# A transformer tail cut into blocks of 512 tokens, with the last denominators partly summed by TensorE

## The chip, the cores and the metric

The kernel runs on one core of a Trainium2 chip. TensorE multiplies matrices, VectorE, ScalarE and GpSimd work on elements (the profile calls them PE, DVE, ACT and POOL), and SP issues DMAs. The metric is the device time of one execution in microseconds (us); the median of three runs is given. Each engine works through its own list of instructions in order, and waits on semaphores where another engine's result is needed.

## The reference

The input x has 2048 tokens with 128 features, in float32. Four layers follow, each as x = x + f(layernorm(x)): windowed attention with 16 heads, a routed LoRA layer, full attention, and a gated network. The change concerns the last two:

```python
def _L1_attn_ref(x, ln_gamma, ln_beta, Wq, Wk, Wv, Wo):   # 16 heads of 64
    xn = layer_norm(x, ln_gamma, ln_beta)
    q, k, v = heads(xn @ Wq), heads(xn @ Wk), heads(xn @ Wv)
    att = einsum('bhid,bhjd->bhij', q, k) / 8 + alibi_bias
    p = softmax(att)
    return merge(einsum('bhij,bhjd->bhid', p, v)) @ Wo

def _L1_ffn_ref(x, w_gate, w_up, w_down):                 # int weights times 1/127, 384 hidden
    h = silu(x @ wg.T) * (x @ wu.T)
    return h @ wd.T

x = x + _L1_attn_ref(_layernorm(x), ...)
x = x + _L1_ffn_ref(_layernorm(x), ...)
```

## The kernel before, in words

Tokens are held in 16 tiles of 128; four tiles make a block of 512. x stays in SBUF in row layout (tokens on partitions), and every product needs the transposed layout (features on partitions), so blocks are transposed on TensorE. For accuracy, the transposed activations are split into a high and a low float16 part (xT_hi by ScalarE, xT_lo by VectorE).

The third layer is the main loop and takes most of the time. It has 32 units: eight pairs of heads times four query blocks of 512 (unit u works on query block u % 4). A unit goes through 16 key tiles, two for each value of K (k = K % 8 is the place inside the unit). For each key tile TensorE computes biases and scores in PSUM banks 0 to 3, ScalarE takes the exponential of both heads into an SBUF slot of PS (L865), and TensorE multiplies it with the values into bank 4 (PV, lines 676 and 678). Banks 5 to 7 rotate among all other products of the loop. These are called items and are numbered ahead of time by `numbers()`: maxima of future units ("max", L565 on TensorE, L1093 on VectorE), projections for the next pair of heads, "mrow", "den" (the softmax denominators of the previous unit), and "out" (its product with the output weights). `side_item(K)` says which item belongs to which K.

The denominators are column sums of the exponentials over all 16 key tiles. VectorE adds the first four tiles (L1141, in 16 pieces), GpSimd adds the other twelve one after another into accP (L1279, L1283) and then VectorE's part (L1272); a product with ones on TensorE (L603) sums over partitions. For units 0 to 30 the row of denominators travels by DMA through a small reciprocal (L1149), and GpSimd normalises (L1292) behind its sixth addition of the next unit. The last unit has no next one: VectorE takes the reciprocal of the full 128x512 tile (L1177) and multiplies (L1180). "out" gives the attention output of a block, transposed, and VectorE adds it up over the pairs of heads in `wide` (L1130).

Behind the loop, the order before the change is: den and out of the last unit; 16 transposes of `wide` (L712) and four additions to x (L1185); `norm(4)`, one layer norm over all 16 tiles (VectorE L916 to L933, ScalarE L742 and L744); 16 transposes (L411); copies to xT_hi (L891) and xT_lo (L1197). Then come four rounds of the gated network: three pairs of gate and up products (L727, L728) into two bank pairs used in turn, silu on ScalarE (L896), the product hid on VectorE (L1202), and the down products of the previous block (L1307) with the last residual (L1316). Each block of the output is stored as it gets ready (L400). The integer weights are loaded by SP after the first of the 16 transposes (L394, L395) and cast by VectorE (L1193) behind `norm(4)`.

Of the kernel before, what the change touches and what calls it, by code (L numbers as in the profile page):

```python
# [60 lines left out]
NORM_OF = (0, 1, 3, 4)  # L61
# [32 lines left out]
def side_item(K):  # L94

    u, k = divmod(K, 8)
    n, qb = divmod(u, NQ)
    if k == 2:
        return ("den", u - 1) if u else None
    if k == 7:  # L100
        return ("out", u - 1) if u else None
    if k == 6:
        return ("mrow", u + 1) if u + 1 < NU else None
    if (qb, k) in NEXT_PAIR and n + 1 < NP:
        kind, c = NEXT_PAIR[(qb, k)]
        return (kind, n + 1, c)
    return None
# [14 lines left out]
def numbers():  # L122
# [9 lines left out]
    order += [("den", NU - 1), ("out", NU - 1)]  # L132
# [5 lines left out]
MXB = 3  # L138

# [23 lines left out]
def build(nc, io):  # L163
    ctx = ExitStack()
    with ctx:
# [107 lines left out]
        wgi = arena[:, 0:HID].bitcast(I32)  # L273
        wui = arena[:, HID:2 * HID].bitcast(I32)
        wdi = arena[:, 2 * HID:3 * HID].bitcast(I32)
        wg = A16[:, 4096:4096 + HID]
        wu = A16[:, 4096 + HID:4096 + 2 * HID]
        wd = arena[:, 2560:2560 + HID].rearrange("p (k d) -> p k d", k=NH)
# [35 lines left out]
        yt_mm, x3_s = sem("yt_mm"), sem("x3_s")  # L314
# [20 lines left out]
        def _(sp):  # L335
# [49 lines left out]
            for u in range(1, NU):  # L385
                n, qb = divmod(u, NQ)
                if qb == 1 and 1 <= n < NP - 1:
                    sp.wait_ge(qk_done, NQ * NT * n)
                    load_tables(n + 1)
                rows_of(u - 1)  # L390

            sp.wait_ge(yt_mm, 1)
            for dst, name in ((wgi, "w_gate"), (wui, "w_up")):
                sp.dma_start(dst, io[name]).then_inc(wcv, 16)  # L394
            sp.dma_start(wdi.rearrange("p (k d) -> p k d", k=NH),  # L395
                         io["w_down"].rearrange("(k p) d -> p k d", p=P)).then_inc(wcv, 16)
# [8 lines left out]
        def _(pe):  # L405
# [163 lines left out]
            def item(it_):  # L569
# [28 lines left out]
                elif kind == "den":  # L598
                    u = it_[1]
                    pe.wait_ge(sum_pool, NADD * (u + 1))  # L600
                    await_bank(pe, g)
                    for h in range(2):
                        last = nc.tensor.matmul(bank[HALVES[h], :], ones1[:, :], accP[:, u % 2, h, :],  # L603
                                                start=True, stop=True)
# [100 lines left out]
            u = NU - 1  # L705
            item(("den", u))
            item(("out", u))
            await_item(pe, NUMBER[("out", u)])
            for c in range(4):
                for j in range(4):  # L710
                    tt = 4 * c + j
                    last = nc.tensor.transpose(ps[:, c, j * P:(j + 1) * P], wide[:, tt * P:(tt + 1) * P], ident[:, :])  # L712
                last.then_inc(yt_mm, 1)


            transposes(3, xn)
            pe.wait_ge(w_split, 5)
            for c in range(4):
                pe.wait_ge(tr_ev, 12 + c + 1)
                cols = slice(W0 + 512 * c, W0 + 512 * c + 512)  # L720
                for k in range(NH):
# [3 lines left out]
                    for i, w in enumerate((wg, wu)):  # L725
                        o = ps[:, 4 + 2 * (u % 2) + i, :]
                        nc.tensor.matmul(o, w[:, k * P:(k + 1) * P], xT_hi[:, cols], start=True, stop=False)  # L727
                        last = nc.tensor.matmul(o, w[:, k * P:(k + 1) * P], xT_lo[:, cols], start=False, stop=True)  # L728
                    last.then_inc(gu_mm, 1)
                if c:  # L730
                    down(pe, nc, c - 1, ps, hid, wd, h_s, dn_mm)
            down(pe, nc, 3, ps, hid, wd, h_s, dn_mm)
# [3 lines left out]
        def _(act):  # L736
# [141 lines left out]
            for K in range(NS // 2):  # L878
# [4 lines left out]
                if K and K % 8 == 0:  # L883
                    evacuate(K // 8 - 1)
            evacuate(NU - 1)


            norm(4)
            for c in range(4):
                act.wait_ge(tr, 12 + c + 1)  # L890
                nc.scalar.copy(xT_hi[:, W0 + 512 * c:W0 + 512 * c + 512], ps[:, c, :]).then_inc(hi_ev, 1)  # L891
            for u in range(4 * NH):
                act.wait_ge(gu_mm, u + 1)
                if u >= 2:
                    act.wait_ge(h_s, u - 1)
                nc.scalar.activation(silu[:, u % 2, :], ps[:, 4 + 2 * (u % 2), :], ACT.Silu,  # L896
                                     scale=WSCALE).then_inc(silu_s, 1)
# [3 lines left out]
        def _(dve):  # L901
# [195 lines left out]

            def maxima_done(u):
# [10 lines left out]
            def item(it_):  # L1109
# [4 lines left out]
                if kind in ("k", "q"):  # L1114
# [7 lines left out]
                                                   op1=ALU.subtract).then_inc(mx_free[g % MXB], 1)  # L1122
                elif kind == "out":
# [49 lines left out]
            u = NU - 1  # L1173
            g = NUMBER[("den", u)]
            dve.wait_ge(o_done, u)
            dve.wait_ge(mx_full, g + 1)
            nc.vector.reciprocal(rec_b[:, :], ps[:, 5 + g % MXB, :]).then_inc(mx_free[g % MXB], 1)  # L1177
            dve.wait_ge(pv_evac, NU)
            await_item(dve, g)
            nc.vector.tensor_tensor(o_nrm[:, :], o_raw[:, :], rec_b[:, :], ALU.mult).then_inc(o_done, 1)  # L1180
            item(("out", u))
            for c in range(4):
                dve.wait_ge(yt_mm, c + 1)
                xs = x[:, 4 * c:4 * c + 4, :].rearrange("p t d -> p (t d)")
                last = nc.vector.tensor_tensor(xs, ps[:, c, :], xs, ALU.add)  # L1185
            link(last)


            dve.wait_ge(pv_done, NS)
            norm(4, x[:, :, :], xn)  # L1190
            dve.wait_ge(wcv, 48)
            for dst, src in ((wg, wgi), (wu, wui), (wd.rearrange("p k d -> p (k d)"), wdi)):
                nc.vector.tensor_copy(dst, src).then_inc(w_split, 1)  # L1193
            for c in range(4):
                dve.wait_ge(hi_ev, 8 + c + 1)
# [259 lines left out]
```

## Time and profile before

| | us |
|---|---|
| median of three runs | 1574.65 |
| all three | 1574.22, 1574.65, 1577.40 |
| the profiled execution | 1576.98 |
| its span, first to last instruction | 1575.2 |

| engine | busy us | share of the span |
|---|---|---|
| TensorE | 1393.4 | 88% |
| VectorE | 1256.2 | 80% |
| GpSimd | 1062.7 | 67% |
| ScalarE | 739.8 | 47% |

The span is cut into 40 slices on the page, of 39.4 us each. The shares are averages over stages with different limits: in the main loop TensorE has hardly a gap, behind it (the last 64 us) every engine waits most of the time. Matmuls are pipelined, so two rows can overlap.

### The profile page before, as it was taken

To read this page: it belongs to the slowest core of one execution; us is meant where nothing else is said; L and a number is where in the kernel's file an instruction comes from. 1 tells how busy PE (TensorE), PEld (TensorE's weight loads), DVE (VectorE), ACT (ScalarE), POOL (GpSimd) and SP (SyncE) were. 2 spreads that over 40 slices of the span, in tenths; PEclk is the share of its full clock that TensorE was granted. 3 is DMA by queue.
4 is the path that set the end of the run, shared out by engine and by line. 5 is a ranking of instruction groups with operands and counts; after the bars stand their busy time and mean duration, and the time that the engine had idled before them with its cause. 6 is when DMAs were issued, how large, how long until landed. Compare 5 with 4: busy or idle time off the path is not lost.

```text
span 1575.2 us, 31832 instructions
## 1 busy us (share of the span) xinstructions
PE 1393.4 (88%) x11944; PEld 599.0 (38%) x11944; DVE 1256.2 (80%) x3199; ACT 739.8 (47%) x1026; POOL 1062.7 (67%) x526
## 2 busy tenths in 40 slices
PE   3577732699999999999999999999999999999956
PEld 2466632233333333333333333333333333333324
DVE  7888877688888888878887888888888888888525
ACT  4322322255545555555455455545555554545513
POOL 5466520047787778777777887788778877888850
PEclk9677876589999999999999999999999999999978
DMA  3000010000000000000000000000000000000000
GB/s 102 2 0 0 0 54 0 1 1 8 8 8 17 8 9 8 16 9 8 8 17 8 9 8 17 9 15 12 13 8 8 17 8 8 8 8 8 11 20 27
DMA packets 37527, 20.04 MB, mean 13 GB/s; under 512 B 27280, under 2 KB 32400, under 8 KB 37264
## 3 DMA queue, kind: packets, MB, share of 16 engines
q1 hardware_dynamic: 37392, 18.21, 4.6%
q8 instruction: 88, 1.44, 0.4%
q14 instruction: 47, 0.39, 0.1%
HBM read 16.89 MB, written 1.18 MB: 11 GB/s over the span
## 4 chain that ended last, share of the span: by engine, by line
PE 68%; DVE 10%; ACT 3%; POOL 3%; issue 3%; POOLq 0%; DVEq 0%
PE ps L676 24%; PE ps L565 8%; PE ps L658 6%; PE ps L652 6%; PE ps L655 6%; PE ps L635 5%; POOL accP L1283 3%; DVE junk L1093 3%; PE ps L581 2%; PE ps L603 2%; PE ps L610 2%; DVE arena L1141 2%; PE ps L590 2%; PE ps L664 2%; ACT big L865 1%
## 5 line engine op out<-in xcount | busy, mean ns | idle before, releaser
L1283 POOL TENSOR_TENSOR accP<-accP,big 128x1024 f32<-128x1024 f32 x320 | 754.7, 2358 | 96.0 <-ACT big L865 60.1
L1093 DVE CUSTOM_DVE_ANT_0 junk<-ps,dist 128x512 f16<-128x512 f32 x1024 | 664.7, 687 | 172.3 <-PE ps L565 172.0
L865 ACT ACTIVATE big<-ps 128x1024 f32<-128x1024 f32 x512 | 496.5, 1021 | 531.2 <-PE ps L658 386.5
L676 PE MATMUL ps<-big,arena 128*64 128x512 f32 x1024 | 485.1, 596 | 0.0
L678 PE MATMUL ps<-big,arena 128*64 128x512 f32 x1024 | 485.1, 596 | 0.0
L1141 DVE TENSOR_REDUCE arena<-big 128x64 f32<-128x256 f32 x512 | 278.0, 596 | 9.2 <-POOL accP L1272 9.2
L1279 POOL TENSOR_TENSOR accP<-big 128x1024 f32<-128x1024 f32 x32 | 75.5, 2360 | 258.8 <-ACT big L865 258.8
L565 PE MATMUL ps<-arena 64*128 64x512 f16 x1024 | 201.6, 389 | 24.5 <-DVE mx L1093 23.0
L676 PEld LDWEIGHTS ps<-big,arena 128*64 128x64 f32 x1024 | 130.7, 137 | 214.4 <-issue 157.1
L652 PE MATMUL ps<-arena 64*128 64x512 f16 x1024 | 194.9, 377 | 0.0
L658 PE MATMUL ps<-arena 64*128 64x512 f16 x1024 | 194.8, 377 | 0.0
L655 PE MATMUL ps<-arena 64*128 64x512 f16 x1024 | 194.8, 377 | 0.0
L678 PEld LDWEIGHTS ps<-big,arena 128*64 128x64 f32 x1024 | 130.6, 137 | 0.0
L635 PEld LDWEIGHTS ps<-arena,BK 32*128 32x128 f16 x1216 | 26.7, 91 | 206.9 <-issue 157.8
L635 PE MATMUL ps<-arena,BK 32*128 32x512 f16 (+3 forms) x1216 | 101.3, 350 | 0.0
L1234 POOL TENSOR_TENSOR big<-arena,big 128x512 f16<-128x512 f16 x64 | 74.8, 1190 | 32.8 <-PE ps L472 20.6
L565 PEld LDWEIGHTS ps<-arena 64*128 64x128 f16 x1024 | 51.2, 94 | 119.6 <-issue 83.2
L1093 DVE DVE_READ_ACCUMULATOR2_ANT mx<- 128x1 f32 x1024 | 85.6, 84 | 0.0
L1272 POOL TENSOR_TENSOR accP<-accP,arena 128x1024 f32<-128x1024 f32 x32 | 75.4, 2355 | 4.6
L411 PE MATMUL ps<-ident,wide 128*128 128x128 f32 x64 | 14.3, 416 | 69.0 <-DVE wide L933 69.0
L658 PEld LDWEIGHTS ps<-arena 64*128 64x128 f16 x1024 | 50.0, 94 | 60.9 <-issue 0.5
L1119 DVE SCALAR_TENSOR_TENSOR arena<-ps,arena 128x512 f16<-128x512 f32 x64 | 44.3, 692 | 36.0 <-ACT arena L828 27.5
(171 smaller groups left out, 1728.2 us busy)
## 6 DMA issues: line engine op xcount, KB each, us to landing
rec_b<-rec_row SPq DMA_DIRECT2D x62, 128.0 KB, 2.9
BK<-in_bk SPq DMA_DIRECT2D x32, 52.0 KB
big<-in_w SPq DMA_DIRECT2D x1, 1536.0 KB, 7.3
diag<-in_diag SPq DMA_DIRECT2D x8, 128.0 KB
out<-x SPq DMA_DIRECT2D x4, 256.0 KB, 2.3
dist<-in_dist SPq DMA_DIRECT2D x1, 992.0 KB, 5.2
den_c<-den_sb SPq DMA_DIRECT2D x62, 2.0 KB, 2.0
rec_row<-rec_c SPq DMA_DIRECT2D x62, 2.0 KB, 1.5
```

Source lines behind the costliest of these rows:

```text
L565: nc.tensor.matmul(ps[:, 5 + g % MXB, :], HIS[rows, n % 2, t * P:(t + 1) * P], HI[rows, n % 2, 1, 512 * c:512 * c + 512], start=True, stop ...
L635: nc.tensor.matmul(ps[:, 2 * odd + h, c0:c1], BK[row:row + 32, a, side, J // 2, :], BQ[row:row + 32, q0 + c0:q0 + c1], start=side == 1 or ...
L652: nc.tensor.matmul(S[h], HI[hd[h], a, 1, key], HI[hd[h], a, 0, qs], start=False, stop=False, skip_group_check=True)
L655: nc.tensor.matmul(S[h], HI[hd[h], a, 1, key], LO[hd[h], a, 0, qs], start=False, stop=False, skip_group_check=True)
L658: last = nc.tensor.matmul(S[h], LO[hd[h], a, 1, key], HI[hd[h], a, 0, qs], start=False, stop=not on_diag, skip_group_check=True)
L676: nc.tensor.matmul(PV[0:64, :], V1[:, a, J, 0:64], PS[:, place(s), 0, :], start=J == 0, stop=J == NT - 1)
L678: nc.tensor.matmul(PV[64:128, :], V1[:, a, J, 64:128], PS[:, place(s), 1, :], start=J == 0, stop=J == NT - 1).then_inc(pv_done, 1)
L865: nc.scalar.activation(PS[:, place(s), :, :], ps[:, b:b + 2, :], ACT.Exp).then_inc(exp_done, 1)
L1093: nc.vector.tensor_tensor_reduce(out=junk[:, g % MXB, :], in0=ps[:, 5 + g % MXB, :], in1=dist[:, c0:c0 + 512], scale=1.0, scalar=-3.0e38, ...
L1141: nc.vector.reduce_sum(accD[:, h, cs], PS[:, 0:NDVE, h, cs].rearrange("p s q -> p q s"), AX.X).then_inc(sum_dve, 1)
L1279: nc.gpsimd.tensor_tensor(accP[:, u % 2, :, :], PS[:, place(s - 1), :, :], PS[:, place(s), :, :], ALU.add).then_inc(sum_pool, 1)
L1283: nc.gpsimd.tensor_tensor(accP[:, u % 2, :, :], accP[:, u % 2, :, :], PS[:, place(s), :, :], ALU.add).then_inc(sum_pool, 1)
```

## The change

The main loop keeps its form. In its last four units some work is added, and all that follows the loop is written anew, block by block.

- **Early weights.** SP loads the integer weights at unit 28, into the space of w1_hi, whose last reader is the projection item ("v", 7, 3); VectorE casts them in unit 29 into the space of w1_lo.
- **Blocks 0 and 1 in the loop.** New items ("yt", 0) and ("yt", 1) at k = 0 of units 30 and 31 transpose `wide` for blocks 0 and 1, VectorE adds them to x and takes statistics (bn_stats, bn_aggr) at the end of unit 30 and at k = 5 of unit 31.
- **Own layer norms.** Each block has its own mean and variance; the square root is taken by ScalarE for blocks 0 and 1 together, then for 2, then for 3. ScalarE, not VectorE, applies the norm, as activations of one tile each with scale and bias per partition, into `wide`.
- **Denominators of the last unit.** GpSimd adds only the key tiles up to 11 (NLAST = 8 additions in place of 12); tiles 12 to 15 are summed by TensorE, which multiplies their exponentials with ones into the same bank (NPE = 4).
- **Last output product.** The reciprocal and multiply of the last unit are done in four pieces of 128 columns. The product with the output weights has the normalised tile as its stationary operand, so it comes out in row layout; it is added in bank 4 to block 3 of `wide`, which products with the identity bring there. No item "out" and no transposes follow.
- **Order behind the loop.** Each engine's list is written out by hand; the core of it:

```diff
+            await_item(pe, NUMBER[("out", NU - 2)])
+            for j in range(4):
+                tt = 8 + j
+                last = nc.tensor.transpose(ps[:, 1, j * P:(j + 1) * P], wide[:, tt * P:(tt + 1) * P], ident[:, :])
+            last.then_inc(yt2, 1)
+            normal_t(0)
+            pe.wait_ge(w_split, 5)
+            gate_up(0)
+            item(("den", NU - 1))
+            pe.wait_ge(pv_evac, NU)
+            for j in range(4):
+                cs = slice(3 * QW + P * j, 3 * QW + P * j + P)
+                nc.tensor.matmul(PV[:, P * j:P * j + P], wide[:, cs], ident[:, :], start=j == 0, stop=False,
+                                 skip_group_check=True)
+            normal_t(1)
+            gate_up(1)
+            for j in range(4):
+                pe.wait_ge(on3, j + 1)
+                last = nc.tensor.matmul(PV[:, P * j:P * j + P], o_nrm[:, P * j:P * j + P], wo1[:, NP - 1, :],
+                                        start=False, stop=j == 3, skip_group_check=True)
+            last.then_inc(y3, 1)
+            down(0)
+            normal_t(2)
+            gate_up(2)
+            down(1)
+            normal_t(3)
+            down(2)
+            gate_up(3)
+            down(3)
...
+            def normal(c):
+
+                act.wait_ge(rstd_s, max(c, 1))
+                for tt in range(4 * c, 4 * c + 4):
+                    last = nc.scalar.activation(wide[:, P * tt:P * tt + P], x[:, tt, :], ACT.Identity,
+                                                bias=nmr4[:, tt:tt + 1], scale=rstd4[:, tt:tt + 1])
+                last.then_inc(xn_s, 1)
...
+            deviations(0, 2)
+            normal(0)
             evacuate(NU - 1)
...
+            high(0)
+            normal(1)
+            deviations(2, 3)
+            normal(2)
+            silus(0)
+            high(1)
+            silus(1)
+            high(2)
+            silus(2)
+            deviations(3, 4)
+            normal(3)
+            high(3)
+            silus(3)
...
+            def statistics(c):
+
+                for tt in range(4 * c, 4 * c + 4):
+                    last = nc.vector.bn_stats(bst[:, tt, :], x[:, tt, :])
+                link(last)
+                for tt in range(4 * c, 4 * c + 4):
+                    last = nc.vector.bn_aggr(mv[:, tt, :], bst[:, tt, :])
+                link(last)
+                nc.vector.tensor_scalar(var4[:, 4 * c:4 * c + 4], mv[:, 4 * c:4 * c + 4, 1], EPS, None,
+                                        ALU.add).then_inc(var_s, 1)
...
+            factors(0, 2, 1)
+            link(residual1(2, ps[:, 1, :], yt2, 1))
+            statistics(2)
+            factors(2, 3, 2)
+            low(0)
+            hidden(0)
+            g = NUMBER[("den", NU - 1)]
+            dve.wait_ge(o_done, NU - 1)
+            dve.wait_ge(mx_full, g + 1)
+            dve.wait_ge(pv_evac, NU)
+            for j in range(4):
+                cs = slice(P * j, P * j + P)
+                link(nc.vector.reciprocal(rec_b[:, cs], ps[:, DEN, cs]))
+                nc.vector.tensor_tensor(o_nrm[:, cs], o_raw[:, cs], rec_b[:, cs], ALU.mult).then_inc(on3, 1)
+            low(1)
+            hidden(1)
+            link(residual1(3, PV, y3, 1))
+            statistics(3)
+            residual2(0)
+            low(2)
+            hidden(2)
+            factors(3, 4, 3)
+            residual2(1)
+            low(3)
+            residual2(2)
+            hidden(3)
+            residual2(3)
```

`gate_up(c)` makes the three pairs of gate and up products of block c, `normal_t(c)` transposes its normalised tiles, `high` and `low` write the two float16 parts, `down(c)` now always writes to the bank of the last denominators and so waits for the residual of block c - 1, and `residual2(c)` adds its result to x. `link` lets VectorE wait for its own last instruction.

## Rows read from the trace of the kernel before

**Rows 1.** The page's slices: the granted TensorE clock and the DMA engines, in tenths.

```profile
PEclk9677876589999999999999999999999999999978
DMA  3000010000000000000000000000000000000000
```

**Rows 2.** Timeline of TensorE from the loop's end: start, duration, engine, line, operation, count, [wait].

```profile
1510.46 0.59 PE L676 MATMUL ps<-big,arena 128*64 128x512 f32 x1
...
1510.89 0.59 PE L676 MATMUL ps<-big,arena 128*64 128x512 f32 x1
...
1520.67 1.98 PE L603 MATMUL ps<-accP,ones 128*64 128x512 f32 x4 [9.18 <-POOL accP L1272]
...
1529.74 3.56 PE L712 MATMUL ps<-ident,wide 128*128 128x128 f32 x16 [0.80 <-DVE wide L1130]
1543.00 3.67 PE L411 MATMUL ps<-ident,wide 128*128 128x128 f32 x16 [9.69 <-DVE wide L933]
...
1554.18 2.84 PE L1307 MATMUL ps<-arena 128*128 128x128 f32 x24
...
1559.30 0.39 PE L727 MATMUL ps<-xT_hi,arena 128*128 128x512 f16 x1 [0.55 <-DVE arena L1202]
...
1565.29 0.39 PE L727 MATMUL ps<-xT_hi,arena 128*128 128x512 f16 x1 [0.55 <-DVE arena L1202]
...
1566.16 5.52 PE L1307 MATMUL ps<-arena 128*128 128x128 f32 x48
```

**Rows 3.** Timeline of GpSimd in the last unit and behind it.

```profile
1505.84 12.30 POOL L1283 TENSOR_TENSOR accP<-accP,big 128x1024 f32<-128x1024 f32 x5
1518.28 2.34 POOL L1272 TENSOR_TENSOR accP<-accP,arena 128x1024 f32<-128x1024 f32 x1
```

**Rows 4.** Timeline of VectorE in the last 70 us.

```profile
1508.11 0.69 DVE L1130 TENSOR_TENSOR wide<-ps,wide 128x512 f32<-128x512 f32 x1 [12.08 <-PE ps L610]
1508.71 1.63 DVE L1141 TENSOR_REDUCE arena<-big 128x64 f32<-128x256 f32 x3
1522.76 3.36 DVE L1177 RECIPROCAL rec_b<-ps 128x512 f32<-128x512 f32 x1 [12.42 <-PE ps L603]
...
1544.67 0.89 DVE L1193 CAST arena<-arena 128x384 f16<-128x384 int32 x3
...
1571.72 0.69 DVE L1316 SCALAR_TENSOR_TENSOR x<-ps,x 128x512 f32<-128x512 f32 x1 [1.99 <-PE ps L1307]
```

**Rows 5.** Timeline of ScalarE in the same stretch.

```profile
1547.32 1.28 ACT L896 ACT_TABLE_LOAD   x1
1548.61 1.08 ACT L896 ACTIVATE arena<-ps 128x512 f32<-128x512 f32 x2
...
1553.52 0.60 ACT L896 ACTIVATE arena<-ps 128x512 f32<-128x512 f32 x1 [0.99 <-PE ps L728]
```

**Rows 6.** Groups by form, whole span: busy us, mean ns | idle before.

```profile
L1010 DVE TENSOR_TENSOR big<-ps,big 128x128 f32<-128x128 f32 x64 | 13.8, 256 | 0.0
...
L1149 DVE RECIPROCAL rec_c<-den_c 128x8 f32<-128x8 f32 x31 | 6.2, 200 | 1.8 <-DMA den_c<-den_sb 1.8
```

**Rows 7.** Groups by form, ScalarE.

```profile
L842 ACT ACTIVATE arena<-ps,qmask 128x128 f16<-128x128 f32 x128 | 36.6, 380 | 7.1 <-PE ps L597 7.1
```

**Rows 8.** Timeline of VectorE in unit 29, and of TensorE at the denominators of unit 30.

```profile
1430.70 0.69 DVE L1093 CUSTOM_DVE_ANT_0 junk<-ps,dist 128x512 f16<-128x512 f32 x1 [0.17 <-PE ps L565]
...
1487.24 1.08 PE L603 MATMUL ps<-accP,ones 128*64 128x512 f32 x4 [0.78 <-POOL accP L1272]
```

**Rows 9.** Windows: stretch, length, TensorE busy (count), granted clock, DMA share, GB/s.

```profile
1515.00:1516.00 1.00, 0.00 (x0) 1.00 0.00 0
1516.00:1517.00 1.00, 0.00 (x0) 0.50 0.00 0
...
1536.00:1537.00 1.00, 0.00 (x0) 0.74 0.00 0
...
1546.50:1547.00 0.50, 0.50 (x3) 0.78 0.00 0
```

## The prediction: the new chain worked out from these rows

> **What bounds the kernel now.** I read the page first: TensorE's granted clock stands at 9 tenths without a break from the tenth to the 38th slice, but at 7 and 8 in the last two [rows 1], so the end is unlike the loop. The change touches the main loop only in its last four units and everything behind it, so I read the end of the timeline engine by engine. The reader sees a chain there in which one engine works at a time. TensorE starts the last values product of the loop at 1510.90 and then sits idle for 9.18 us [rows 2], because GpSimd is still adding: five additions until 1518.14 and the final one until 1520.6 [rows 3]. Then come, one behind another, the denominator product (1.98 us), one reciprocal over 512 columns (3.36) and a multiply (0.69), the output product (as many passes, so as long), 16 transposes (3.56), a layer norm over all 16 tiles in which TensorE is idle for 9.69 us, again 16 transposes, and four rounds of the gated network, 5.99 us each (the third product pair starts at 1559.30 and again at 1565.29), until the last VectorE residual at 1571.72 [rows 2, 4]. The span ends at 1575.2, that is 2.8 us after that residual's end. So 64 us lie behind the loop, and in them no engine is full: what counts is the length of the chain, and TensorE's clock on it.
>
> **What the change removes.** All of it is this chain. The wait for GpSimd goes; the transposes and norms of blocks 0 and 1 move into the last two units; those of blocks 2 and 3 overlap other work. I work out the new chain on the time axis of the old trace, from the issue end of the last values product, 1510.90 + 0.43 (0.43 is the spacing at which pairs of 512-column fp32 passes start, at 1510.46 and 1510.89 [rows 2]) = 1511.33. Prices: a 512-column VectorE operation 0.69 [rows 4]; a 512-column ScalarE copy or silu 0.60 [rows 5]; a 128-column VectorE operation 0.26 [rows 6], small ones (8 columns) 0.20 [rows 6]; four 128-column activations 4 x 0.286 = 1.15 (36.6 us over 128) [rows 7]. Four transposes: 3.67/16 x 4 = 0.92 at the low clock [rows 2]; the same denominator product takes 1.98 at the low and 1.08 at the full clock [rows 2, 8], so I take 0.46 at full clock, 0.6 until the result can be read.
>
> **The new chain, step by step, TensorE at full clock.**
> (1) Transposes of block 2: readable at 1511.95. VectorE adds the residual (0.69) and takes the new statistics: 4 bn_stats, 4 bn_aggr, one tensor_scalar. No row shows bn_stats; a lower bound is nine small operations with their overlap (1.5 us), an upper one eight 128-column passes at 0.26 plus 0.2 (2.3). I take 4 x 0.26 + 4 x 0.14 + 0.2 = 1.85, since bn_aggr reads 6 columns only. Variance at 1514.6. ScalarE's square root, taken as a small operation of 0.2, VectorE's two small ones 0.4, hand-offs of about 0.05 each: 1515.3. Then the low part of block 0, 0.69: 1516.05. This order of VectorE's queue matters: block 0 is normalised by 1512.0 and its high part is there at 1513.3, but its low part stands behind the work for block 2. The first Sqrt load (1.28 [rows 5]) comes right behind ScalarE's last exp, while VectorE still makes column sums (until 1510.34 [rows 4]): hidden.
> (2) gate_up(0) starts at 1516.05. ScalarE writes block 2's normalised tiles until 1516.5 and then needs the Silu table (1.28): first silu at 1517.75, 0.65 later than TensorE alone would allow. Silu 0.60, hidden 0.69, then the third pair of products (0.87): 1519.97.
> (3) Denominator: four key tiles x 2 passes x 0.43 = 3.44, plus 1.08 for GpSimd's part: 1524.5. GpSimd now ends at 1510.4 + 2.35 = 1512.8 (its last addition waits for VectorE's column sums), so its 9.18 us are gone and 11 us of slack cover it.
> (4) Four reciprocals of 128 columns, each 3.36/4 plus fixed cost = 0.95, with a multiply of 0.29 and a linked wait: 4 x 1.30 = 5.2, against 3.36 + 0.69 before. 1529.7. low(1) is queued behind them: 1530.4.
> (5) gate_up(1): one round of the old trace is 5.99 long, of which the down product is 2.68 (5.52 for two less 2.84 for one [rows 2]), so 3.31: 1533.75. The output product in row layout (8 passes, 0.9), down(0) 2.68, transposes of block 2: readable at 1537.9. High 0.6, then low 0.69 behind residual2(0): 1539.3.
> (6) gate_up(2) 3.31, down(1) 2.68: 1545.3. Meanwhile ScalarE: last silu 1543.5, Sqrt table 1.28, root, factors 0.4, four activations 1.15: 1546.6; transposes until 1547.1, a gap of 1.3.
> (7) down(2) 2.68, gate_up(3) 3.31: 1553.1; last silu and hidden 1.5; down(3) 2.84; residual 0.7; store 2.8 as before: 1561.0.
> Old chain 1575.2, new chain 1561.0: 14.2 us less.
>
> **What it adds to the loop.** yt(0), four transposes (0.46) and a VectorE addition, falls into unit 30. From the first addition of that unit GpSimd works without a gap, and the denominator product waits 0.78 us for it at 1487.24 [rows 8]; the start of GpSimd's run hangs on TensorE, so 0.46 counts. yt(1) comes before that same wait: 0.46 of the 0.78 hides it. The statistics of blocks 0 and 1 come where VectorE idles (12.08 us in unit 31 [rows 4]). The three weight casts (0.89 together [rows 4]) sit in unit 29, where VectorE waits only 0.17 us for TensorE between maxima [rows 8]; three PSUM banks absorb most, I take 0.2. If nothing hides: 0.92 + 0.89 + 1.4 for both additions = 3.2. Taken: 0.65, bounds 0 and 3.2. The three weight loads are put ahead of unit 27's denominator rows on SP's queue, in a stretch in which the page's DMA line is at 0 [rows 1]. They cost nothing: even delayed by the three issues, the reciprocal rows are needed only behind GpSimd's sixth addition, 2.46 us each (12.30/5 [rows 3]), some 14 us into the unit.
>
> **The clock.** After the loop the granted clock stayed at full speed for some 4.5 us of idleness and was at half from 1516; after the 16 transposes that end at 1533.3 it fell within 1536 to 1537, 3.2 us of idleness [rows 9]. It came back at 1546.6, after 3.6 us of unbroken work from 1543.0. The new chain has TensorE idle from 1512.6 to 1516.05 (3.4 us) and, while VectorE makes reciprocals, from 1525.85 to 1530.4 (4.6 us). The second gap is longer than both of those after which it fell, so I count it: gate_up(1) starts at 1.2 GHz, 3.3 becomes 4.5 to 5.9, with return after about 3.7 us: +1.9 taken (+1.2 to +3.4). The first gap is between the two: gate_up(0) partly waits for the Silu table anyway, +0.6 taken (0 to +1.4).
> The Trainium skill, "TensorE: Matmul & The Clock Gate", section "HAM oscillation — how this bites in real kernels", warns that short bursts with waits between re-throttle TensorE and pay the recovery each time, which speaks against cutting the tail in blocks; rows 9 agree with it, and by it both gaps count in full (+4.8 in place of 2.5).
>
> **Sum.** 14.2 - 0.65 - 2.5 = 11.0 us less than the profiled execution. That one took 1576.98 (span 1575.2), the three timed runs 1574.22 to 1577.4 with median 1574.65. Profiled: 1566.0, span 1564.1. Median: 1574.65 - 11.0 = 1563.6.
>
> **Rivals.**
> A (forecast, 0.52): pipeline as worked out, clock lost in the second gap, perhaps in the first. 1563.6, own range 1561.5 to 1565.5.
> B (0.17): the clock holds through both gaps. For it: it outlasted at least 3 us each time. Against: a 4.6 us gap. 1574.65 - 13.5 = 1561.1.
> C (0.16): small operations and hand-offs dearer. Three on the chain: statistics +0.45, four activations with two per-partition operands +0.4 (the 128-column mean with overlap in is 380 ns), and table switches. ScalarE now switches Sqrt, Silu, Sqrt, Silu, twice more than before; the rows give 1.28 us each and the silu starts 0.01 us after it [rows 5]. With three switches on the chain costing about 1 us more than their row: +4, 1567.5.
> The Trainium skill, "ScalarE: Activation LUTs", section "What ACT_TABLE_LOAD costs", states a drain of about 1.38 us on top of the load at each switch; rows 5 don't show it; by that figure three exposed switches would add an estimated 3 to 4 us, which is case C.
> D (0.10): the loop hides nothing: +2.6 on the forecast, 1566.2, and with a lost bank rhythm 1568.
> E (0.03, slower): the clock falls in the first gap and stays at 1.2 GHz, because TensorE never works 3.6 us without a wait. TensorE pieces on the chain: four gate_up 10.4, four down 10.7, denominator 4.5, the rest 1.8 = 27.4; doubled, less some 3 us of hand-offs that the longer products cover: +24. 1574.65 - 13.5 + 24 = 1585. It decides once more than half (13.5 of 27.4) runs at half clock. Against: the old network rounds kept full clock with waits of 0.5 and 1.5 us in each [rows 2, 9].
> F (0.02): the blocks don't overlap, since one wait in an in-order queue holds each next block back; then only GpSimd's 9.2 us go, less 2 us more reciprocals and 3.4 us key tiles: 1571.
>
> **Chances.** This kernel's measurement can tell about 0.2% (3 us). Faster by more: A to D and most of F, 0.95; within: 0.02; slower: 0.03. Range 1559.8 to 1568.2, from B less 1.3 us of run scatter to C and D with theirs.
>
> **What would show it.** GpSimd's last addition ends about 8 us earlier; TensorE idle for 3.4 and 4.6 us in the first 20 us behind the loop, clock 0.5 at the end of the second; four table loads of 1.28; rounds of about 6.5 us at the end; loop end within 1 us of before. Wrong would be: a TensorE wait over 2 us behind gate_up(1), bn_stats over 0.5 us, or unit 29 or 30 longer by over 1 us.

## The result, and the profile after

The changed kernel takes 1572.55 us (median of 13 runs, 1570.17 to 1573.94), the kernel before 1575.96 beside it (13 runs, 1574.22 to 1578.07): ratio 0.9978, 95% interval [0.9969, 0.9986]. It is 3.4 us faster; 11.0 were forecast, and 1572.55 lies outside the range of 1559.8 to 1568.2. The profiled execution took 1570.66, span 1568.9, against 1576.98 and 1575.2. Of the executions of the experiments below, two slow ones (2779.6 and 6106.7 us) are left out of every median and ratio.

The two profiled spans differ by 6.3 us, but 3.24 of these lie ahead of anything that the change touches: the first `exp` of unit 28 starts at 1371.22, before at 1374.46. The same code runs up to there, and this start moved from 1371.69 to 1374.54 among the profiles of the experiments too. So I compare stretches from the start of unit 28 on (200.70 us before, 197.65 after, 3.05 less), which agrees with the medians. The first rows are ScalarE's timeline where units 28 and 30 begin (start, duration, engine, line, operation, count, [wait]).

```profile
1371.22 1.94 ACT L926 ACTIVATE big<-ps 128x1024 f32<-128x1024 f32 x2 [3.39 <-PE ps L688]
...
1446.35 1.94 ACT L926 ACTIVATE big<-ps 128x1024 f32<-128x1024 f32 x2 [3.00 <-PE ps L682]
```

The stretches, all from such starts (us):

| stretch | before | after | difference | forecast |
|---|---|---|---|---|
| units 28 and 29 | 70.18 | 75.13 | +4.95 | +0.2 |
| unit 30 | 34.02 | 34.58 | +0.56 | +0.45 |
| unit 31, to the start of the last values product | 32.24 | 32.33 | +0.09 | 0 |
| from there to the end of the span | 64.26 | 55.61 | -8.65 | -11.65 |
| sum | 200.70 | 197.65 | -3.05 | -11.0 |

The new tail came, most of it. What is missing is 5.0 us in the loop, nearly all in one place, and 3.0 behind it.

**The place in the loop.** VectorE, GpSimd and TensorE of the changed kernel in unit 29, from three timelines and from narrow windows that show single operations.

```profile
1427.17 4.00 DVE L1295 CAST w_lo<-w_hi 128x384 f16<-128x384 int32 x3
1427.17 1.31 DVE L1295 CAST w_lo<-w_hi 128x384 f16<-128x384 int32 x1
1428.67 2.50 DVE L1295 CAST w_lo<-w_hi 128x384 f32<-128x384 int32 x1
...
1425.91 2.35 POOL L1427 TENSOR_TENSOR accP<-accP,big 128x1024 f32<-128x1024 f32 x1
1428.41 2.54 POOL L1427 TENSOR_TENSOR accP<-accP,big 128x1024 f32<-128x1024 f32 x1
...
1431.92 0.61 PE L576 MATMUL ps<-arena 64*128 64x512 f16 x2 [3.24 <-DVE mx L1185]
1432.46 1.11 PE L700 MATMUL ps<-big,arena 128*64 128x512 f32 x1
1433.37 1.06 PE L700 MATMUL ps<-big,arena 128*64 128x512 f32 x1
```

The three weight casts took 0.89 us together in the old tail [rows 4], where GpSimd had nothing to do. Here they take 4.00. The first ends at 1428.48, 0.22 behind the end of GpSimd's addition (1425.91 + 2.35 = 1428.26); the third at 1431.17, 0.22 behind the end of the next (1428.41 + 2.54 = 1430.95). That next addition in turn took 2.54 instead of 2.35. TensorE has no free bank meanwhile and waits 3.24 us, and then its passes start 0.85 to 0.91 apart instead of 0.43, because the granted clock has fallen. The windows (stretch, length, busy time and count of PE, PEld, DVE, ACT, POOL, then granted clock, DMA share, GB/s) show both falls and those of the tail:

```profile
1430.00:1433.50 3.50, 1.58 (x6) 0.56 (x8) 3.34 (x8) 0.01 (x1) 3.36 (x3) 0.77 0.11 34
1433.50:1435.30 1.80, 1.80 (x8) 0.35 (x4) 1.65 (x6) 0.00 (x0) 1.80 (x2) 0.51 0.02 5
...
1517.20:1524.00 6.80, 3.38 (x11) 1.16 (x9) 1.01 (x4) 5.85 (x13) 0.00 (x0) 0.50 0.00 0
...
1534.30:1541.10 6.80, 5.21 (x13) 2.03 (x14) 2.88 (x5) 1.19 (x2) 0.00 (x0) 0.50 0.00 0
```

**The place in the tail.** VectorE, GpSimd, ScalarE and TensorE behind the last values product, which starts at 1513.26.

```profile
1512.84 2.31 DVE L1212 SCALAR_TENSOR_TENSOR nmr<-mv,rstd 128x8 f32<-128x8 f32 x1
...
1515.78 0.87 DVE L1199 BATCH_NORM_STATS2 bst<-x 128x6 f32<-128x128 f32 x4
1516.69 0.38 DVE L1202 BATCH_NORM_AGGREGATE mv<-bst 128x2 f32<-128x6 f32 x4
...
1520.25 0.16 DVE L1212 SCALAR_TENSOR_TENSOR nmr<-mv,rstd 128x4 f32<-128x4 f32 x1
...
1512.77 2.35 POOL L1416 TENSOR_TENSOR accP<-accP,arena 128x1024 f32<-128x1024 f32 x1 [2.24 <-DVE arena L1260]
...
1515.18 1.65 ACT L956 ACTIVATE wide<-x,nmr,rstd 128x128 f32<-128x128 f32 x4 [3.14 <-DVE nmr L1212]
1522.11 1.28 ACT L971 ACT_TABLE_LOAD   x1
1523.40 0.60 ACT L971 ACTIVATE arena<-ps 128x512 f32<-128x512 f32 x1
...
1521.16 0.58 PE L749 MATMUL ps<-xT_hi,w_lo 128*128 128x512 f16 x1 [3.42 <-DVE xT_lo L1306]
1525.75 3.65 PE L615 MATMUL ps<-big,ones 128*64 128x512 f32 x16
1535.89 0.61 PE L749 MATMUL ps<-xT_hi,w_lo 128*128 128x512 f16 x1 [4.10 <-DVE xT_lo L1306]
```

An operation on eight columns (L1212, two operands in SBUF) takes 2.31 us here; on four columns, seven microseconds later, it takes 0.16. It ends at 1515.15; GpSimd's last addition, which started 0.07 ahead of it, ends at 1515.12. GpSimd has become free as early as forecast ([rows 3] has its end at 1520.6), and just so its last addition now lies beside the norm's small operations.

### The profile page after: what moved, and what is told of

The parts are those of the page before. It is cut to its first block, busy times and chain, and to the rows that moved or that the text cites. A ratio compares the mean times of both kernels' runs of the same rounds, so it can differ in the third digit from the quotient of the medians.

```text
span 1568.9 us, 31904 instructions
## 1 busy us (share of the span) xinstructions
PE 1392.1 (89%) x11952; PEld 596.0 (38%) x11968; DVE 1257.8 (80%) x3230; ACT 745.9 (48%) x1042; POOL 1053.7 (67%) x522
## 4 chain that ended last, share of the span: by engine, by line
PE 69%; DVE 10%; ACT 4%; issue 3%; POOL 2%; POOLq 0%; DVEq 0%
PE ps L700 24%; PE ps L576 8%; PE ps L676 6%; PE ps L682 6%; PE ps L679 6%; PE ps L659 5%; DVE junk L1185 3%; PE ps L592 2%; PE ps L619 2%; PE ps L634 2%; DVE arena L1260 2%; PE ps L601 2%; PE ps L688 2%; POOL accP L1427 2%; ACT big L926 1%
## 5 line engine op out<-in xcount | busy, mean ns | idle before, releaser
L1427 POOL TENSOR_TENSOR accP<-accP,big 128x1024 f32<-128x1024 f32 x316 | 745.4, 2359 | 94.8 <-ACT big L926 59.7
L576 PEld LDWEIGHTS ps<-arena 64*128 64x128 f16 x1024 | 51.3, 94 | 123.0 <-issue 86.8
L682 PEld LDWEIGHTS ps<-arena 64*128 64x128 f16 x1024 | 50.1, 94 | 60.8 <-issue 0.5
L679 PEld LDWEIGHTS ps<-arena 64*128 64x128 f16 x1024 | 50.1, 94 | 51.8 <-issue 0.2
```

The lines of the kernel that those rows point to most:

```text
L576: nc.tensor.matmul(ps[:, 5 + g % MXB, :], HIS[rows, n % 2, t * P:(t + 1) * P], HI[rows, n % 2, 1, 512 * c:512 * c + 512], start=True, stop ...
L679: nc.tensor.matmul(S[h], HI[hd[h], a, 1, key], LO[hd[h], a, 0, qs], start=False, stop=False, skip_group_check=True)
L682: last = nc.tensor.matmul(S[h], LO[hd[h], a, 1, key], HI[hd[h], a, 0, qs], start=False, stop=not on_diag, skip_group_check=True)
L1427: nc.gpsimd.tensor_tensor(accP[:, u % 2, :, :], accP[:, u % 2, :, :], PS[:, place(s), :, :], ALU.add).then_inc(sum_pool, 1)
```

## The experiments

The theory: VectorE and GpSimd exclude each other for some of VectorE's operations, so that a cast, or an operation with two SBUF operands, that meets a running addition waits for its end; the two places above are this, and the fall of the clock in unit 29 follows from the first. The rival: it is the work added to VectorE in a unit without room, whatever its form, and the tail is long of itself. Each experiment is the changed kernel with the edit named; its stretches are read as above, from one profiled execution; the table stands behind the first four.

**The casts in another form, same place.** A maximum over an axis of length 1 writes the same numbers.

```diff
-                        nc.vector.tensor_copy(dst, src).then_inc(w_split, 1)
+                        nc.vector.reduce_max(dst, src.unsqueeze(2), AX.X).then_inc(w_split, 1)
```

> Edit: the three weight casts of unit 29 stay on VectorE at the same place, but are made by a max reduction over an axis of length 1, one SBUF operand and no copy form. Theory (a copy-form cast takes the SBUF port that GpSimd also uses, so each cast waits until a running addition of GpSimd ends): each is about 0.45 to 0.6 us at once, together under 1.7 us in place of 4.00, TensorE's wait of 3.24 us in unit 29 shrinks to under 1 us, the granted clock does not fall there, and the stretch from unit 28 to the end gets about 4 to 5 us shorter than in the changed kernel (197.65 us). Rival 1 (the new bank numbering, or any work at all on VectorE between the maxima of unit 29, breaks the rhythm): the wait stays at 3 us and the time does not change. Rival 2 (the casts waited for the weight DMA): the same, no change.

1567.61 us, ratio 0.9945 [0.9933, 0.9958]. VectorE's timeline, GpSimd's and TensorE's one wait:

```profile
1429.96 1.46 DVE L1295 TENSOR_REDUCE w_lo<-w_hi 128x384 f16<-128x384 int32 x3
...
1428.71 2.36 POOL L1427 TENSOR_TENSOR accP<-accP,big 128x1024 f32<-128x1024 f32 x1
...
1432.17 0.39 PE L576 MATMUL ps<-arena 64*128 64x512 f16 x2 [0.69 <-DVE mx L1185]
```

They start at 1429.96, 1430.42 and 1430.88, all while that addition runs (until 1431.07), and each takes 0.54 us: 1.46 us for the three. TensorE waits 0.69 instead of 3.24, and the clock stays at full speed. As much VectorE work in the same place, and units 28 and 29 give back 4.1 of the 4.95 us. The rival's part is at most the rest, 0.8.

**The casts where nobody waits.** They are moved behind block 0's statistics in unit 30.

```diff
-                if u == NU - 3 and k == 4:
+                if u == NU - 2 and k == 7:
+                    await_item(dve, NUMBER[("yt", 0)])
+                    statistics(0)
                     dve.wait_ge(wcv, 48)
                     for dst, src in ((wg, wgi), (wu, wui), (wd.rearrange("p k d -> p (k d)"), wdi)):
                         nc.vector.tensor_copy(dst, src).then_inc(w_split, 1)
-                if u == NU - 2 and k == 7:
-                    await_item(dve, NUMBER[("yt", 0)])
-                    statistics(0)
```

> Edit: the three casts move to the end of unit 30 (k = 7, behind the statistics of block 0), where VectorE has nothing to do for some 9 us. Theory: they may still last 2 to 5 us together, since GpSimd's additions run there too, but nobody waits; the loop ends 5.0 us earlier relative to unit 28, as does the kernel (stretch 192.7, time about 1567.5 us). Rival (bank numbering): no change, 1572.5.

1565.84 us, ratio 0.9937 [0.9922, 0.9951]. The casts still meet an addition:

```profile
1477.33 3.05 DVE L1297 CAST w_lo<-w_hi 128x384 f16<-128x384 int32 x3
...
1475.02 7.58 POOL L1426 TENSOR_TENSOR accP<-accP,big 128x1024 f32<-128x1024 f32 x3
```

3.05 us instead of 0.89, the middle one 2.51 of it, but unit 30 is not longer for it (34.58 in both), and unit 31 by 0.17 (32.50 against 32.33). The wait costs where VectorE feeds TensorE, and next to nothing where it doesn't.

**GpSimd's last addition behind the small operations.**

```diff
+                    if u == NU - 1:
+                        pool.wait_ge(rstd_s, 1)
                     pool.wait_ge(sum_dve, PIECES * (u + 1))
```

> Edit: GpSimd's last addition (VectorE's part into accP, unit 31) waits until VectorE has the factors of blocks 0 and 1. Casts stay as in the change. Theory (the operation on two SBUF operands for nmr, 2.31 us where its like takes 0.16, waited for that addition at the shared port): it takes under 0.3 us, the residual of block 2 starts some 0.7 us and the norm of block 0 some 2.2 us earlier, gate_up(0) starts 1.5 to 2.2 us earlier relative to the loop's end; the denominator product has over 8 us of slack against the later addition. Stretch about 195.6, time about 1570.5. Rival (the operation was slow for a reason of its own, such as its first use): still about 2.3 us, no change.

1569.60 us, ratio 0.9953 [0.9936, 0.9970]. In the timeline of VectorE and GpSimd the same operation is back at its own length:

```profile
1515.24 0.17 DVE L1212 SCALAR_TENSOR_TENSOR nmr<-mv,rstd 128x8 f32<-128x8 f32 x1
...
1515.48 2.36 POOL L1418 TENSOR_TENSOR accP<-accP,arena 128x1024 f32<-128x1024 f32 x1 [2.54 <-DVE nmr L1212]
```

Block 0's first gate product starts 5.55 us behind the last values product instead of 7.90. GpSimd ends later and nobody waits for it.

**Both together** (the casts in unit 30, the late addition).

> Edits of the second and the third run together. Theory: the two waits lie in different stretches, so the gains add: 5.0 + 2.0 = 7 us less than the changed kernel, 1565.5, stretch about 190.7. Rival (the earlier gate_up(0) meets another wait at once, such as the Silu table load): only 5 to 6 us.

1564.11 us, ratio 0.9924 [0.9911, 0.9937], 11.45 us less than the kernel before beside it (1575.56), where the forecast was 11.0.

| stretch (us) | before | after | casts by maximum | casts in unit 30 | late addition | both |
|---|---|---|---|---|---|---|
| units 28, 29 | 70.18 | 75.13 | 71.00 | 70.13 | 74.94 | 70.15 |
| unit 30 | 34.02 | 34.58 | 34.58 | 34.58 | 34.58 | 34.58 |
| unit 31 | 32.24 | 32.33 | 32.31 | 32.50 | 32.28 | 32.49 |
| tail | 64.26 | 55.61 | 54.51 | 54.84 | 53.01 | 53.20 |

The tail also moves by about 1 us between kernels whose tails are the same code (55.61, 54.51, 54.84). Of this, 0.2 lies ahead of block 0's products (7.90 us behind the values, then 7.70 and 7.69); the rest is the moment at which the clock returns. In the changed kernel and in the one with both edits it stays at half until some 5 us behind block 1's first gate product, and from that product to block 2's it takes 10.72 and 10.69 us. With the casts as a maximum or in unit 30 the clock is back after 2.7 and 3.0 us, and it takes 9.75. Windows of TensorE alone (stretch, length, busy and count, granted clock, DMA share, GB/s): with both edits, whose products start at 1530.82, and with the casts in unit 30, where they start at 1531.73.

```profile
1535.00:1536.00 1.00, 1.00 (x4) 0.53 0.00 0
...
1534.00:1535.00 1.00, 1.00 (x4) 0.64 0.00 0
```

With both edits, VectorE still waits once ahead of block 0's low part, for block 2's square root, which stands behind the norm of block 1 in ScalarE's list:

```profile
1513.19 1.65 ACT L956 ACTIVATE wide<-x,nmr,rstd 128x128 f32<-128x128 f32 x4
...
1514.96 0.18 DVE L1211 RECIPROCAL rstd<-sd 128x4 f32<-128x4 f32 x1 [0.97 <-ACT sd L950]
```

**The clock's price.** Both edits, and 13 and 17 extra 512-column products into a free bank ahead of the gate products of blocks 0 and 1, so that TensorE isn't idle in the two gaps.

> Edit, on top of the fourth run's kernel: TensorE gets matmuls without use (512 columns, float16, into a free bank) in its two idle stretches behind the loop, 13 before gate_up(0) and 17 before gate_up(1), sized to end before the wait does (13 x 0.215 = 2.8 us in a gap of 3.4, 17 x 0.215 = 3.7 us in one of 4.1). Nothing else changes. Theory (the clock falls in both gaps and its price is the 2.5 us of the prediction's sum): the granted clock stays at full speed from the loop to the end, the products of gate_up(0) and gate_up(1) start every 0.215 us in place of 0.43, and the tail behind the last values product is 1.8 to 3.0 us shorter than the fourth run's 53.2 us; time about 1561.6. Rival (the slow products are covered by the Silu table load and the hand-offs): under 0.8 us.

1563.66 us, ratio 0.9925 [0.9909, 0.9942]. Windows from the loop to the end, and TensorE's timeline:

```profile
1514.00:1534.00 20.00, 16.68 (x80) 6.87 (x79) 9.53 (x18) 7.46 (x15) 0.00 (x0) 1.00 0.00 1
1534.00:1562.00 28.00, 19.11 (x139) 14.88 (x136) 11.57 (x26) 9.77 (x16) 0.00 (x0) 1.00 0.13 38
...
1519.85 0.39 PE L749 MATMUL ps<-xT_hi,w_lo 128*128 128x512 f16 x1 [1.81 <-DVE arena L1322]
1530.96 0.39 PE L749 MATMUL ps<-xT_hi,w_lo 128*128 128x512 f16 x1 [0.43 <-DVE xT_lo L1314]
...
1539.86 0.39 PE L749 MATMUL ps<-xT_hi,w_lo 128*128 128x512 f16 x1 [1.40 <-DVE xT_lo L1314]
```

The clock is full throughout and the tail is 51.43 instead of 53.20, 1.8 us less; the medians differ by 0.45 us, which is less than they can tell apart (1561.6 was expected), so the gain stands on one profiled execution of each. All of the 1.8 is in the second gap: from block 1's first gate product to block 2's 8.90 us (1539.86 - 1530.96) against 10.69 with both edits alone. The first gap costs nothing, though the clock fell in it too: at full clock TensorE waits 1.81 us at 1519.85 instead of 0.38, because the Silu table load sets the first silu either way.

**All key tiles summed by GpSimd again** (the casts in unit 30, `NPE = 0`, the late addition not in it).

> Edit, on top of the second run's kernel (casts moved, GpSimd's last addition not held back): NPE = 0, so GpSimd adds all twelve key tiles of the last unit as before the change, and TensorE sums none. Theory (the port): GpSimd then adds without a gap until some 12 us behind the loop's end, and VectorE's operations with two SBUF operands and its copy-form operations in that stretch (nmr of blocks 0 and 1, variance of block 2, nmr of block 2) each wait for the end of a running addition, up to 2.3 us each; gate_up(0) starts 2 to 5 us later than in the second run (7.7 us behind the last values product), while TensorE saves 3.5 us of summing but must wait for GpSimd; sum 1 to 4 us slower than the second run. Rival (no port; only the order counts): TensorE's own sum of four tiles costs 3.5 us on the path and GpSimd is through when gate_up(0) is, so the kernel gets 1 to 3 us faster.

1564.2 us, ratio 0.9929 [0.9912, 0.9945], with a tail of 53.07 where the same kernel with `NPE = 4` has 54.84. VectorE, GpSimd and TensorE:

```profile
1512.68 1.57 DVE L1204 TENSOR_SCALAR var<-mv 128x4 f32<-128x4 f32 x1
1514.74 1.99 DVE L1212 SCALAR_TENSOR_TENSOR nmr<-mv,rstd 128x4 f32<-128x4 f32 x1
...
1516.86 2.35 POOL L1415 TENSOR_TENSOR accP<-accP,arena 128x1024 f32<-128x1024 f32 x1
...
1522.25 1.08 PE L619 MATMUL ps<-accP,ones 128*64 128x512 f32 x4
```

The waits are there, on two of the small operations that the expectation names, and block 0's products start 8.06 us behind the values. That is only 0.4 later than with `NPE = 4`, not 2 to 5, and the expected 1 to 4 us of loss did not come: GpSimd is done at 1519.2 and its sum is wanted at 1522.25, so nobody waits for it, and the 16 passes of L615 (3.65 us) are gone from the path. The tail is 1.8 shorter, as the rival had it, though the medians' intervals overlap. Beside the kernel with both edits it is even (53.20 and 1564.11 us): there block 0's products start 2.53 us earlier, and the way from the denominators to block 1's products is 3.28 longer. So TensorE's sum of the last four tiles buys nothing that these runs show once the blocks of the norm are pipelined: what takes the 9.18 us wait [rows 2] away is that block 0's products fill it. `NPE = 0` together with the late addition was not run.

**The lists woven.** Both edits, and the order written anew: block 1's low part ahead of the denominators, and hidden products between the pieces of the reciprocal; the four key tiles' passes around and between block 0's product pairs; the down products of blocks 0 and 1 between the product pairs of the next block, with three banks for the outputs of all four; the Silu table asked for before block 1's norm. TensorE's list in part:

```diff
+            gate_up(0, 0)
+            gate_up(0, 1)
+            den_end(13)
+            gate_up(0, 2)
+            den_end(14)
+            normal_t(1)
+            den_end(15)
...
+            gate_up(1, 0)
+            gate_up(1, 1)
+            normal_t(2)
+            down(0)
+            gate_up(1, 2)
```

> Edit, on top of the fourth run's kernel: the lists behind the loop are woven. TensorE sums the four key tiles one by one between the three product pairs of gate_up(0), with the transposes of block 1 among them, transposes block 2 and makes down(0) inside gate_up(1), and down(1) inside gate_up(2); VectorE makes low(1) ahead of the denominators, and the hidden products between its reciprocal pieces; ScalarE loads the Silu table right behind the square root of block 2, then norms block 1. down uses three banks. Theory (with the port waits gone the rest of the tail is bound by the order of the in-order lists, above all low(1) behind 5 us of reciprocals, and by the clock falling in the gaps): the tail is about 43 us in place of 53.2, no idle stretch of TensorE behind gate_up(0) is over 2.5 us, the clock holds there, and the time is 1553 to 1557. Rival (each engine's queue just meets the next wait): the tail is over 50 us, 1561 or more.

1558.54 us, ratio 0.9890 [0.9873, 0.9906]; tail 47.11 us. TensorE's timeline and windows:

```profile
1541.59 1.11 PE L738 MATMUL ps<-ident,wide 128*128 128x128 f32 x4 [4.29 <-ACT wide L986]
1542.50 5.18 PE L769 MATMUL ps<-w_lo,arena 128*128 128x128 f32 x24
...
1500.00:1540.60 40.60, 34.98 (x242) 17.89 (x238) 20.24 (x51) 22.32 (x40) 11.16 (x6) 1.00 0.02 7
1540.60:1547.40 6.80, 5.81 (x27) 5.81 (x28) 1.29 (x2) 2.81 (x5) 0.00 (x0) 0.50 0.13 39
```

TensorE never loses the clock until 1540.6; both gaps of the change are gone. The tail is 4 us longer than expected. The largest piece of that is one wait of 4.29 us for block 3's norm, whose table load stands behind silu 8 on ScalarE, and the half clock behind it (24 passes in 5.18 us, not 2.84).

**Block 3's norm ahead of silu 8.** The woven kernel with this order on ScalarE, the norm's factors ahead of `residual2(0)` and block 3's low part ahead of hidden product 8 on VectorE, and `gate_up(3, 0)` ahead of `down(2)` on TensorE:

```diff
             silu_of(7)
-            silu_of(8)
             deviations(3, 4)
             normal(3)
             high(3)
+            silu_of(8)
```

> The woven tail of before, with one block's norm moved on ScalarE: deviations and normalization of block 3 stand ahead of silu 8 instead of behind it, and in TensorE's list block 3's first gate and up product stands ahead of block 2's down product. In the woven run TensorE waited 4.29 us for block 3's norm at 1541.59, because the square root's table load was queued behind silu 8 (1537.34), though block 3's statistics were done at 1534.6. Theory (that order was all that held the norm): the table load starts at about 1534.5 and the norm is done at about 1538, the wait is under 1.5 us, the clock doesn't fall, block 2's down product takes 2.8 us instead of 5.2; tail 41 to 43 us instead of 47.1, about 1554. Rival (the norm's own chain through two engines is the bound, and silu 8 behind it now waits for a table load of its own that stands on the path): a new wait of 3 us or more in front of block 2's down product or block 3's gate and up product, tail over 45 us, over 1557.

1556.87 us, ratio 0.9882 [0.9865, 0.9898]; tail 44.45 us. ScalarE, TensorE, windows of TensorE alone:

```profile
1533.14 1.28 ACT L981 ACT_TABLE_LOAD   x1
...
1536.79 0.66 PE L738 MATMUL ps<-ident,wide 128*128 128x128 f32 x4 [0.76 <-ACT wide L987]
1538.84 0.39 PE L751 MATMUL ps<-xT_hi,w_lo 128*128 128x512 f16 x1 [1.40 <-DVE xT_lo L1343]
1540.75 3.89 PE L769 MATMUL ps<-w_lo,arena 128*128 128x128 f32 x24 [0.47 <-DVE arena L1350]
...
1539.00:1539.50 0.50, 0.50 (x3) 0.85 0.00 0
1539.50:1540.00 0.50, 0.50 (x2) 0.50 0.00 0
```

The wait went from 4.29 to 0.76 us, as the theory had it, and the tail lost 2.7. The other half of the expectation missed: the clock fell all the same, between 1539.0 and 1539.5, behind two shorter waits (0.76 and 1.40 us); a third of 0.47 follows, and the down product took 3.89 us. So the tail is between the two expectations (41 to 43, over 45). This is the fastest version, 18.5 us below before.

## Why the prediction missed

The direction held, and most of the chain behind the loop came as worked out. Two small costs on VectorE were sized from rows beside an idle GpSimd, and they are most of the 8 us missing. By its own steps:

**What it adds to the loop, the casts: the step that failed.** I took 0.2 us, and 0.89 at most if nothing hid them, with the 0.89 from a row of a stretch in which GpSimd was idle [rows 4]. Moved into unit 29 they took 4.00 us, and with the clock that followed the unit pair grew by 4.95. Of this, 4.1 to 5.0 go away when the same numbers are written by an operation that doesn't wait for GpSimd, or in a unit that doesn't wait for them. The bound of 3.2 us for the whole loop was no bound: the loop took 5.60. A duration taken from beside an idle engine was carried to beside a busy one. My own mark, unit 29 or 30 longer by over 1 us, is what came. The Trainium skill, "SBUF — State Buffer", section "Who interferes with whom", says that casts in the two-port modes lock a port pair shared with GpSimd for the whole instruction, that "A DVE instruction with two SBUF inputs contends with a GpSimd instruction that reads SBUF", and that a tensor_reduce never contends on trn2. The trace agrees on all three: 1.31 and 2.50 us, 2.31 us, and 1.46 us for three.

The trace of before had shown it too, in rows that I passed over. VectorE and GpSimd before the change, at the start and at 210 us:

```profile
9.57 5.73 DVE L917 TENSOR_SCALAR stat<-stat 128x16 f32<-128x16 f32 x1
...
8.13 7.14 POOL L1218 MEMSET arena<- 128x8448 f16 x1
...
210.14 2.67 DVE L927 TENSOR_SCALAR stat<-stat 128x16 f32<-128x16 f32 x1
...
210.03 2.74 POOL L1260 CAST w_hi<-big 128x3072 f16<-128x3072 f32 x1 [9.34 <-DMA big<-in_w]
...
20.24 0.17 DVE L927 TENSOR_SCALAR stat<-stat 128x16 f32<-128x16 f32 x1
```

An operation on 16 columns takes 0.17 us, and 5.73 or 2.67 when it meets GpSimd, each time until 0.03 to 0.04 behind the end of GpSimd's operation (15.27 and 212.77).

**The tail**, from the start of the last values product, by the marks of TensorE's timeline (us; the forecast includes its 2.5 for the clock):

| from, to | forecast | after | both edits | filled |
|---|---|---|---|---|
| last values, gate_up(0) | 5.15 | 7.90 | 5.53 | 5.47 |
| gate_up(0), denominators | 4.52 | 4.59 | 4.59 | 4.68 |
| denominators, gate_up(1) | 10.43 | 10.14 | 10.14 | 10.14 |
| gate_up(1), gate_up(2) | 10.8 | 10.72 | 10.69 | 8.90 |
| gate_up(2), block 3's transposes | 7.3 | 7.79 | 7.78 | 7.78 |
| transposes, end | 14.4 | 14.47 | 14.46 | 14.46 |

- Step (1) is the second that failed: VectorE's small operations were 0.2 each by their row, and one took 2.31. With the addition moved, 5.53 against 5.15 is left. The step also has the square root of block 2 follow its variance at once, but it stands behind the norm of block 1 on ScalarE: VectorE waits 0.97 us for it (1514.96 above), and the shorter statistics hide part of that.
- The statistics, which no row showed, took 1.49 us from 1515.78 on (0.87 and 0.38 for four each, 0.17 for the last): the lower bound of 1.5, not the 1.85 taken. The four activations took 1.65 instead of 1.15 (rival C had 1.55), since 0.286 each is the busy time of [rows 7] shared out where one lasts 0.380; that is most of the 0.5 us in the fifth row.
- Steps (3) to (5): the first reciprocal starts 4.62 us behind the first denominator pass (forecast 4.5), the four with their multiplies take 4.78 (5.2), the round with the output product 8.90 at full clock (8.9).
- The clock: both gaps lost it, and with both edits 1.8 us was its price, not 2.5. The +0.6 for the first gap was covered by the table load: a cold stretch costs only what isn't waiting for another engine. That the second row agrees (4.52, 4.59) is luck, as it is 4.68 at full clock, where the forecast has 3.92: the first silu comes later than forecast, behind the longer activations. The +1.9 for the second gap agrees in size (1.79), but the clock came back after some 5 us of products where 3.7 was taken; where it came back after 3 us, the price was 0.85 (9.75 less 8.90). By the rule weighed there (the Trainium skill, "TensorE: Matmul & The Clock Gate", section "HAM oscillation — how this bites in real kernels") both gaps count in full, +4.8; the trace agrees that both lose the clock, and measures 1.8.
- Table loads: four of 1.28 us, and the silu starts 0.01 us behind its load (1522.11 to 1523.40). The Trainium skill, "ScalarE: Activation LUTs", section "What ACT_TABLE_LOAD costs", puts a drain of 1.38 us on each switch; the trace leaves 0.01 between load and silu, and 0.01 between the activation before and the load (1520.45 + 1.65 = 1522.10), so none of it is seen here.
- Of the rivals' sums F's 1571 is the nearest, but what it supposes didn't happen: the blocks do overlap. D named the place, the loop, with 2.6 us on top of the forecast, or 4.4 with its lost bank rhythm, where 4.95 came; but it too took 0.89 for the casts.
- The weight loads on SP's queue cost nothing that the traces show, yt(1) 0.09 at most (unit 31); yt(0) cost 0.56 (forecast 0.46).

With both waits gone the loop grows by 0.78 us (0.65 forecast) and the tail shrinks by 11.06 (11.65). Without them the change meets its forecast, as that run shows. Not settled: why the clock comes back after 3 us of products in one execution and after 5 in another.

## What to carry to other kernels

A duration holds for the neighbours that it was measured beside. Before moving a VectorE cast, tensor_scalar or two-SBUF-operand operation next to running GpSimd work, price it at its own time and up to GpSimd's whole operation on top (here 2.35 us, whatever its own size), or write it as a reduction; search the trace for one operation with a maximum far above its median, and look at what GpSimd did then. When a pipeline gives an engine other work to do, ask again whether the part that shortens its old wait is still worth its price: the four key tiles on TensorE bought nothing (tails of 53.20 and 53.07 us).

## What the hardware showed that I had not expected

- A 384-column cast by itself takes 0.35 us; where it met one of GpSimd's 1024-column additions it took 1.31 to 2.51. The same cast written as a maximum over one element takes 0.54, with an addition running beside it.
- A wait of 3.24 us of TensorE inside an otherwise dense loop was followed by a fall of the granted clock to 0.51 (1433.5 to 1435.3); in the last kernel waits of 0.76 and 1.40 us, ending 2.05 us apart, were followed by a fall as well (0.50 from 1539.5 on).
- The same code lost 1.8 us to the same gap in two kernels and 0.85 in two others, by how soon the clock came back (10.72 and 10.69, 9.75 and 9.75 us, where full clock takes 8.90).
- Keeping the clock with filler products bought 1.8 us of a 53 us tail; reordering so that the gaps hold real work bought 6.1 (53.20 to 47.11).
